# P.V with V stationary in four column groups, O accumulated transposed, and the high parts of P made by ScalarE

### Which function is being tuned?

```python
h = relu(layernorm(x)); x = x + gnn(h, adj)        # phase one: expert matmul, adj matmul, batch norm
h = relu(layernorm(x)); x = x + attention(h, adj)  # phase two
# attention, for each of 32 graphs: N = 256 nodes, D = 512, 16 heads of 32
q, k, v = (split_heads(h @ W.T) for W in (Wq, Wk, Wv))
a = einsum('bhnd,bhmd->bhnm', q, k) * D ** -0.5 + (adj + adj)
row_nonzero = any(a != 0, axis=-1)                 # a row of zeros gives zeros
p = softmax(where(row_nonzero, a, -inf)); p = where(isnan(p), 0, p)
o = einsum('bhnm,bhmd->bhnd', p, v)
out = o.reshape(B, N, D) @ Wo.T
```

### Which lines change?

P.V now has the three bf16 parts of V (32 columns of one head) stationary and P^T moving. The four heads of a quad write to four column groups, so four strips of 32 PSUM partitions, and the twelve terms of a head (two parts of P, two halves of the nodes, three parts of V) accumulate in place in PSUM. O comes out transposed. The row sums come from the accumulator of the exponential on ScalarE. Their inverses are spread over partitions by 32 small matmuls per graph, copied by ScalarE, and VectorE scales 128x512 of O^T twice per graph. ScalarE makes the high part of P; GpSimd makes the low part, and the low part of O^T, which VectorE made before. `ps_r` is new, `ps_g` is no longer used for O, the tiles `y`, `x_in` and `result` have one graph's room instead of two, `pt` has eight slots instead of four and `a` four instead of two.

```diff
-            if not isinstance(g, int) or g > 3:
-                wait_alone(sp, pv_in_psum, g - 3)
+            if h % QUAD == 0 and (not isinstance(g, int) or g >= PT_SLOTS):
+                wait_alone(sp, pv_in_psum, KT * (2 * i + u) + h // QUAD - 1)
...
         def split_prob(i, u, h):
-            wait_past(pool, pt_landed[h % 4], 16 * (H // 4 * (2 * i + u) + h // 4))
-            wait_alone(pool, exp_ready, g + 1)
-            pool.tensor_scalar(prob16[:, h % 4, 0], prob[:, h % 2], 1.0, 1.0, ALU.mult, ALU.mult).then_inc(p_hi_ready, 1)
-            pool.wait_ge(p_hi_ready, g + 1)
+            wait_past(pool, pt_landed[(h - 4) % PT_SLOTS], 16 * (2 * b + h // PT_SLOTS + (h % PT_SLOTS >= 4)))
+            wait_alone(pool, p_hi_act, g + 1)
             pool.tensor_tensor(prob16[:, h % 4, 1], prob[:, h % 2], prob16[:, h % 4, 0], ALU.subtract).then_inc(p_lo_ready, 1)
+        def ot_low(i, u, half):
+            wait_alone(pool, ot_hi_ready, n + 1)
+            pool.tensor_tensor(ot[:, 1, 2 * half:2 * half + 2].rearrange("p k n -> p (k n)"), ot_raw[:, half],
+                               ot[:, 0, 2 * half:2 * half + 2].rearrange("p k n -> p (k n)").bitcast(F32),
+                               ALU.subtract).then_inc(ot_lo_ready, 1)
...
+        def copy_scale(i, u, half):
+            wait_past(act, ot_lo_ready, n - 1)
+            act.wait_ge(scale_in_psum, n + 1)
+            act.activation(ot_raw[:, half], ps_r[:, half], ACT.Copy).then_inc(scale_copied, 1)
         def softmax_exp(i, u, h):
-                op = act.activation(prob[:, h % 2, t], a[:, h % 2, t], ACT.Exp, bias=least[:, h % 4, t:t + 1], scale=-1.0)
+                op = act.activation(prob[:, h % 2, t], a[:, h % AS, t], ACT.Exp, bias=least[:, h % AS, t:t + 1], scale=-1.0,
+                                    accum_out=row_sum[:, u, h // HH, t, h % HH:h % HH + 1])
+        def prob_high(i, u, h):
+            wait_past(act, pt_landed[(h - 4) % PT_SLOTS], 16 * (2 * b + h // PT_SLOTS + (h % PT_SLOTS >= 4)))
+            act.wait_ge(exp_ready, H * b + h + 1)
+            act.activation(prob16[:, h % 4, 0], prob[:, h % 2], ACT.Copy).then_inc(p_hi_act, 1)
...
-        def gather_two(i, u, c):
...
+        def row_scales(i, u, half):
+            dve.reciprocal(row_inv[:, half], row_sum[:, u, half]).then_inc(row_inv_ready, 1)
...
+            dve.scalar_tensor_tensor(out=row_scale[:, half], in0=nonzero[:, u, :, heads], scalar=0.0, in1=row_inv[:, half],
+                                     op0=ALU.is_gt, op1=ALU.mult).then_inc(row_scale_ready, 1)
+        def ot_scaled(i, u, half):
+            dve.wait_ge(scale_copied, n + 1)
             dve.wait_ge(pv_in_psum, 2 * (n + 1))
+            dve.tensor_tensor(ot_raw[:, half], ps_o[:, half], ot_raw[:, half], ALU.mult).then_inc(ot_raw_ready, 1)
...
-            for t in range(NT):
-                c = (2 * t + h % 2) * VW
-                for n, (part, m) in enumerate([(part, m) for part in range(2) for m in range(NT)]):
-                    op = pe.matmul(ps_o[:, h // 2 % 2, c:c + VW], pt[:, h % 4, part, t, m], v[:, u, m, h],
-                                   start=(n == 0), stop=(n == 3))
+            for j in range(QUAD):
+                pe.wait_ge(pt_landed[(QUAD * c + j) % PT_SLOTS], 16 * (2 * b + half + 1))
+            out = slice(c % 2 * N, c % 2 * N + N)
+            terms = [(part, m, w) for part in range(2) for m in range(NT) for w in range(3)]
+            for n, (part, m, w) in enumerate(terms):
+                for j in range(QUAD):
+                    h = QUAD * c + j
+                    op = pe.matmul(ps_o[j * HD:(j + 1) * HD, half, out], v[:, u, m, h, w * HD:(w + 1) * HD],
+                                   pt[:, h % PT_SLOTS, part, :, m], start=(n == 0), stop=(n == len(terms) - 1),
+                                   tile_position=(0, j * HD))
             op.then_inc(pv_in_psum, 1)
-        def transpose_o(i, u, half, last):
...
+        def spread_scales(i, u, half):
+            pe.wait_ge(row_scale_ready, n + 1)
+            for c in range(2):
                 for t in range(NT):
+                    for j in range(QUAD):
+                        op = pe.matmul(ps_r[j * HD:(j + 1) * HD, half, c * N + t * P:c * N + (t + 1) * P],
+                                       row_scale[:, half, t, QUAD * c + j:QUAD * c + j + 1].to_broadcast([P, HD]),
+                                       ident[:], start=True, stop=True, tile_position=(0, j * HD))
+            op.then_inc(scale_in_psum, 1)
...
+            if s in AT_SPREAD:
+                spread_scales(i, u, AT_SPREAD.index(s))
+            if s % H in AT_PV and (head := head_at(i, u, s, last)):
+                times_v(head[0], head[1], head[2] // QUAD)
```

More of the change, by code:

```diff
@@ L44 @@
 HALF = KT // 2
-VW = 3 * HD + 2
+VW = 3 * HD
+HH = H // 2
+QUAD = HPT
+PT_SLOTS = 2 * QUAD
+AS = 4
 LEAD = 4
@@ L253, in _ @@
                     sp.wait_ge(out_t_stored[u], 16 * PAIRS)
[L255 to L260, removed]
+                sp.wait_ge(ht_in_psum, B - 1)
+                sp.dma_start(h[:, 0], x_rows[0]).then_inc(graph_landed[0], 16)
+                sp.wait_ge(out_moments_ready, B - 1)
+                sp.dma_start(out_t[:, 0].rearrange("p k n -> p (k n)"), scratch[0]).then_inc(graph_landed[0], 16)
             @block.gpsimd
@@ L617 @@
 AT_V = {0: (10 + MID, 11 + MID), 1: (12 + MID, 12 + MID)}
-AT_O = (13 + EARLY, 17 + EARLY)
+AT_PV = tuple(QUAD * c + QUAD - 1 for c in range(KT))
+AT_INVERSE = (5, 13)
+AT_SPREAD = (6, 14)
+AT_OT = (8, 16)
 OUT = {"qk3": (6 + EARLY, 6 + MID), "h0": (6 + MID, 7 + MID), "h1": (7 + EARLY, 7 + MID),
-       "qk0": (9 + EARLY, 9 + MID), "v0": (11 + EARLY, 11 + MID), "v1": (12 + EARLY, 12 + MID), "o0": (13 + EARLY, 13 + EARLY),
-       "qk1": (14 + EARLY, 14 + MID), "qk2": (16 + EARLY, 16 + MID), "o1": (17 + EARLY, 17 + EARLY)}
+       "qk0": (9 + EARLY, 9 + MID), "v0": (11 + EARLY, 11 + MID), "v1": (12 + EARLY, 12 + MID),
+       "qk1": (14 + EARLY, 14 + MID), "qk2": (16 + EARLY, 16 + MID)}
 FIRST_V = (-4 + MID, -3 + MID)
@@ L637, in phase_two @@
 def phase_two(nc, ctx, hinted, wait_alone, wait_past, x_rows, adj_rows, scratch, out_rows, attn_hi, attn_lo, ident, ident16,
-              neg_half, bn_apply, x_in, y, landed):
+              neg_half, bn_apply, x_in, h2, y, v_rest, landed):
     def sem(name):
@@ L647, in ps @@
         return ctx.enter_context(nc.psum_tensor(name, shape, dt))
+    v_rest = v_rest.rearrange("p k n -> p (k n)").rearrange("p (t d) -> p t d", t=NT)
     adj_in = sb("adj_in", [P, NT, N])
@@ L662, in phase_two @@
     v = sb("v", [P, 2, NT, H, VW], BF16)
-    v_rest = sb("v_rest", [P, NT, D])
-    a = sb("a", [P, 2, NT, N])
-    least = sb("least", [P, 4, NT])
+    a = sb("a", [P, AS, NT, N])
+    least = sb("least", [P, AS, NT])
     nonzero = sb("nonzero", [P, 2, NT, H])
     prob = sb("prob", [P, 2, NT, N])
+    row_sum = sb("row_sum", [P, 2, 2, NT, HH])
+    row_inv = sb("row_inv", [P, 2, NT, HH])
+    row_scale = sb("row_scale", [P, 2, NT, HH])
     prob16 = sb("prob16", [P, 4, 2, NT, N], F16)
[L669 to L673, removed]
+    pt = sb("pt", [P, PT_SLOTS, 2, NT, NT, P], F16)
+    ot_raw = sb("ot_raw", [P, 2, 2 * N])
     ot = sb("ot", [P, 2, KT, N], F32R)
-    result = sb("result", [P, 2, NT, D])
+    result = sb("result", [P, NT, D])
     ps_g = ps("ps_g", [P, 2, 512])
     ps_s = ps("ps_s", [P, 2, NT, N])
-    ps_o = ps("ps_o", [P, 2, 512])
+    ps_o = ps("ps_o", [P, 2, 2 * N])
+    ps_r = ps("ps_r", [P, 2, 2 * N])
     adj_landed = sem("adj_landed")
-    ones_ready = sem("ones_ready")
     bias_ready = sem("bias_ready")
@@ L707, in phase_two @@
     exp_ready = sem("exp_ready")
-    p_hi_ready = sem("p_hi_ready")
+    p_hi_act = sem("p_hi_act")
     p_lo_ready = sem("p_lo_ready")
-    pt_landed = [sem(f"pt_landed{b}") for b in range(4)]
+    pt_landed = [sem(f"pt_landed{b}") for b in range(PT_SLOTS)]
     pv_in_psum = sem("pv_in_psum")
-    o_raw_ready = sem("o_raw_ready")
+    row_inv_ready = sem("row_inv_ready")
     row_scale_ready = sem("row_scale_ready")
-    o_ready = sem("o_ready")
-    ot_in_psum = sem("ot_in_psum")
+    scale_in_psum = sem("scale_in_psum")
+    scale_copied = sem("scale_copied")
+    ot_raw_ready = sem("ot_raw_ready")
     ot_hi_ready = sem("ot_hi_ready")
@@ L719, in phase_two @@
     result_ready = sem("result_ready")
-    stored = [sem(f"stored{u}") for u in range(2)]
+    stored = [sem(f"stored{t}") for t in range(NT)]
     def head_at(i, u, h, last):
@@ L752, in load @@
             b = 2 * i + u
-            sp.dma_start(y[:, u].rearrange("p k n -> p (k n)"), scratch[b]).then_inc(landed[u], 16)
-            sp.dma_start(x_in[:, u], x_rows[b]).then_inc(landed[u], 16)
+            sp.dma_start(y.rearrange("p k n -> p (k n)"), scratch[b]).then_inc(landed[u], 16)
+            sp.dma_start(x_in, x_rows[b]).then_inc(landed[u], 16)
         def load_adj(i, u):
@@ L770, in _ @@
         load_adj(0, 1)
+        sp.wait_ge(x1_ready, NT)
+        load(0, 1)
```

(124 more changed lines are left out.)

29 lines of the change are left out of this document (11 added, 18 removed).

### Where does the old version spend its time?

The page is one execution under the profiler, slowest core; times in us unless marked ns, Lnnn a source line. Parts: engine busy times, 40 slices in busy tenths (PEclk is TensorE's granted clock), DMA queues, the critical chain, the costliest instruction groups (busy, mean ns, idle before and its releaser), DMA issues.

```text
span 2037.7 us, 49236 instructions
## 1 busy us (share of the span) xinstructions
PE 1773.6 (87%) x14594; PEld 1504.3 (74%) x14594; DVE 1674.8 (82%) x4945; ACT 820.6 (40%) x1937; POOL 1305.3 (64%) x1711
## 2 busy tenths in 40 slices
PE   5999999488888888888888888888888888888887
PEld 4888888477777777777777777777777777777775
DVE  5555555588899989888888888889998989998976
ACT  4555554133343333333333333334343334333332
POOL 3433433367777777777777777777777777777764
PEclk9999999788899998988888888899999899999877
DMA  4444443256565555555555555555555555555544
GB/s 171 144 139 144 139 139 104 73 112 120 120 123 120 121 118 119 118 118 117 118 119 119 117 119 117 118 118 124 119 120 118 119 118 124 119 119 119 119 84 94
DMA packets 599266, 244.48 MB, mean 120 GB/s; under 512 B 545906, under 2 KB 562290, under 8 KB 599154
## 3 DMA queue, kind: packets, MB, share of 16 engines
q1 hardware_dynamic: 599154, 243.38, 52.3%
HBM read 75.52 MB, written 33.55 MB: 54 GB/s over the span
## 4 chain that ended last, share of the span: by engine, by line
DVE 30%; PE 28%; issue 16%; POOL 3%; DVEq 2%; ACT 1%; DMA 0%; POOLq 0%; SPq 0%; ACTq 0%
PE ps_g L1216 10%; PE ps_g L1140 8%; DVE a L1006 6%; DVE nonzero L1014 6%; PE ps_s L1172 5%; DVE row_scale L1027 4%; DVE o_raw L1023 4%; PE ps_o L1187 3%; DVE least L1006 2%; DVE k L989 2%; PE ps_g L1125 2%; DVE q L987 2%; DVE v_rest L994 1%; POOL ln_scale L817 1%; DVE ot L1037 1%
## 5 line engine op out<-in xcount | busy, mean ns | idle before, releaser
L837 POOL TENSOR_TENSOR prob<-prob 128x512 f16<-128x512 f32 x512 | 600.9, 1174 | 44.4 <-issue 1.8
L903 ACT ACTIVATE prob<-a,least 128x256 f32<-128x256 f32 x1024 | 453.7, 502 | 389.5 <-DVE least L1006 388.4
L835 POOL TENSOR_SCALAR prob<-prob 128x512 f16<-128x512 f32 x512 | 316.2, 618 | 401.4 <-ACT prob L903 354.0
L1140 PE MATMUL ps_g<-h2t,attn_hi 128*128 128x256 f32 x2048 | 392.8, 319 | 63.1 <-DVE v_rest L994 46.0
L1140 PEld LDWEIGHTS ps_g<-h2t,attn_hi 128*128 128x128 f32 x2048 | 317.6, 215 | 85.3 <-DVE v_rest L994 50.8
L1006 DVE CUSTOM_DVE_ANT_0 a<-ps_s,bias 128x256 f32<-128x256 f32 x1024 | 370.5, 416 | 8.7 <-issue 3.8
L1014 DVE TENSOR_REDUCE nonzero<-a 128x2 f32<-128x512 f32 x512 | 343.1, 676 | 0.0
L1187 PE MATMUL ps_o<-v,pt 128*128 128x98 bf16 x4096 | 292.8, 220 | 8.9 <-DMA pt<-prob 8.1
L1172 PE MATMUL ps_s<-k,q 32*128 32x256 f32 x3072 | 273.5, 313 | 6.3 <-DVE k L989 2.5
L1187 PEld LDWEIGHTS ps_o<-v,pt 128*128 128x128 f16 x4096 | 224.7, 105 | 72.3 <-issue 52.9
L1172 PEld LDWEIGHTS ps_s<-k,q 32*128 32x128 f32 x3072 | 217.9, 202 | 47.2 <-issue 24.5
(11 more groups left out here) (110 smaller groups left out, 2566.8 us busy)
## 6 DMA issues: line engine op xcount, KB each, us to landing
x_in<-in_x SPq DMA_DIRECT2D x32, 512.0 KB, 4.4
out_t_scratch<-out_t SPq DMA_DIRECT2D x32, 512.0 KB, 3.0
h<-in_x SPq DMA_DIRECT2D x32, 512.0 KB, 5.5
out_t<-out_t_scratch SPq DMA_DIRECT2D x32, 512.0 KB, 4.4
out<-result SPq DMA_DIRECT2D x64, 256.0 KB, 2.3
adj_t_in<-in_adj_t SPq DMA_DIRECT2D x32, 256.0 KB, 3.3
adj_in<-in_adj SPq DMA_DIRECT2D x32, 256.0 KB, 5.6
pt<-prob SPq DMA_TRANSPOSE x512, 3.1
```

The source lines that it names most:

```text
L835: pool.tensor_scalar(prob16[:, h % 4, 0], prob[:, h % 2], 1.0, 1.0, ALU.mult, ALU.mult).then_inc(p_hi_ready, 1)
L837: pool.tensor_tensor(prob16[:, h % 4, 1], prob[:, h % 2], prob16[:, h % 4, 0], ALU.subtract).then_inc(p_lo_ready, 1)
L903: op = act.activation(prob[:, h % 2, t], a[:, h % 2, t], ACT.Exp, bias=least[:, h % 4, t:t + 1], scale=-1.0)
L1140: op = pe.matmul(ps_g[:, QK_BANK[t], w * N:(w + 1) * N], (attn_hi, attn_lo)[s][:, w * KT + k, t * P:(t + 1) * P], h2t[:, m, k], start=((s, ...
```

### How long did it take before?

| | |
|---|---|
| median of 3 runs | 2038.4 us (2038.18 to 2039.16) |
| the profiled execution: its own time, its span | 2039.51 us, 2037.7 us |
| TensorE matmul busy (mean granted clock 0.919 of full speed) | 1773.6 us, 87% |
| VectorE busy | 1674.8 us, 82% |
| ScalarE busy | 820.6 us, 40% |
| GpSimd busy | 1305.3 us, 64% |
| chain that ended last | VectorE 30%, TensorE 28%, issue 16%, GpSimd 3% |
| P.V matmuls (line 1187) | 4096, busy 292.8 us |
| GpSimd high part of P (line 835), low part (line 837) | 512 each, 316.2 us and 600.9 us |
| transposing DMAs of P | 512, 3.1 us from issue to landing |

### What happened to the run time?

The edit cost 3.3% of the run time.

The changed kernel takes 2105.4 us (median of 4 runs, 2098.6 to 2112.2) against 2038.8 us before: a ratio of 1.033, interval 1.029 to 1.036. It is slower, although every engine but ScalarE is less busy.

The account below looks back on a forecast made before the run. VectorE was taken as the nearest bound before, TensorE after: 46.5 us per graph instead of about 50.8, so 32 x 4.3 = 138 us saved, plus a little for fewer projection-bank conflicts, giving about 1890 us, range 1800 to 1975.

Parts of the forecast that it names:

- The step that failed: Attention phase: most of TensorE's waits, some 6 us per graph and mostly behind VectorE, go; 46.5 us per graph results.
- TensorE's work: Attention phase: TensorE's busy time stays at 45 us per graph under the new form of P.V.
- VectorE's relief: Attention phase: VectorE sheds 16.8 us per graph and gains 2.7, falling from 45 to about 31 us.
- Rival of the forecast: P.V: column groups do not overlap, 23 us instead of 6 to 7, kernel near 2300 us; slower overall had 0.14.
- The forecast's 0.12 us for one: P.V: one matmul of 256 columns alone costs about 0.12 us.
- its own row: Profile row behind the P.V matmul price: two matmuls of 512 columns take 0.56 us.
- the 6 to 7 forecast: P.V: with four column groups overlapping nearly fully, 48 rounds cost about 6 to 7 us per graph, as before.
- Spreading the scales: Scaling of O: spreading matmuls replace the transposes of O on TensorE at about 1 us more.
- ScalarE had the room: ScalarE takes 16 conversions, at most 16 us on top of 20 us per graph, which fits.

### Why was the prediction wrong?

**Slower, not faster.** The forecast was 1890 us (1800 to 1975), from a graph time of 46.5 us; measured were 2105 us and 53.2 us per graph.

**The step that failed.** The forecast said that TensorE's busy time per graph stays at 45 us "but most of its waits go", because they were waits behind VectorE and VectorE would lose a third of its load; it left 1.5 us of them. The waits did not go, they grew from 6.3 to 9.1 us per graph. They are round trips: TensorE fills a bank of PSUM, the memory it writes to, ScalarE copies the high part out, VectorE the remainder, and only then can TensorE use the bank or the result. Such a wait is the length of the trip less what TensorE has to do meanwhile. The forecast looked only at the length.

**TensorE's work held by a cancellation.** It was 44.6 us per graph before and 44.1 after, as forecast, but the forecast had no term for the clock. The mean granted clock rose from 0.92 to 0.96, worth about 2 us per graph by the estimate from the shares of the two levels, and the work itself grew by about 1.5 us. That the two cancelled was luck.

**The main cause.** The kernel before had heads of P.V and transposes of O, pieces of 0.4 us, standing in those trips. The change merged P.V into four blocks of 1.42 us in slots 3, 7, 11 and 15, outside two of the trips, and deleted the transposes. VectorE, 64% busy, then began the remainder of V 0.03 us after ScalarE's copy where it had begun 1.2 us after it (one graph of each kernel), but TensorE stood idle just as long: 1.4 us in a graph for the remainder of V and 1.5 us for k. The proof: with only the third and fourth block moved, to slots 13 and 16 where these waits were, the kernel took 1953.6 us in place of 2105.4, and both waits were gone. That is 152 us, more than twice the loss of 67 us. Of the 5.0 us per graph that it gave back, 3.6 are waits; the rest fits the clock, which rose from 0.96 to 0.99.

**What the waits grew by.** Those two waits alone grew little, from 2.5 to 2.8 us per graph; they were to shrink and did not. New are 1.0 us for transposed P, ahead of the third block, which is gone too with the blocks moved, and 0.9 us for the low part of O, which the change gave to GpSimd and which no run took back. The wait around the transposes of h, the layer norm's result, was 3.2 us per graph before, half of all, and is 3.7 us for the scales after. It did not hang on VectorE's load: in the kernel before without the scaling of O, VectorE's busy time fell from 45.9 to 37.0 us per graph, and it was 3.7 us. The trip there goes over the layer norm's steps on GpSimd, for whose result VectorE itself idles 1.3 us. The forecast counted it among the waits that go.

**VectorE's relief was real.** In the kernel before, with only the scaling of O left out (about 9 us of VectorE per graph), the time fell from 2038.6 to 1942.3 us. So the idea that VectorE's load held TensorE back was right for the other half of the waits, and about 96 us could be had there; the change lost them by emptying the trips. VectorE's busy time fell from 45.9 to 34.0 us per graph (458.9 and 339.6 us in ten graphs), a little less than the 45 to 31 forecast. The forecast took the 608 ns of each of the two scaling instructions as VectorE's work. They last 0.17 and 0.29 us where no GpSimd instruction was in their way, and the rest of the time they stand behind GpSimd (the rows are in the last part).

**Column groups.** Rival of the forecast: they do not overlap, with about 2300 us. They do: 48 matmuls in 1.42 us, 118 ns for four, as long as one 256-column matmul on the whole array (six in 0.72 us, 120 ns each). The forecast's 0.12 us for one was right, though its own row, two of 512 columns in 0.56 us, gives 0.14. On the upper clock level four blocks take 5.7 us, a little under the 6 to 7 forecast. The Trainium skill, "TensorE: Matmul & The Clock Gate", section "Measured speedup vs the span model", has 2.38 times for three column tiles of 512 columns; this case's trace shows about four times for four tiles of 256 columns. No run here has the page's case.

**Spreading the scales was mis-sized.** The forecast had about 1 us per graph over the transposes of O. By the starts the spreading takes 2.4 us per graph, the transposes took 0.9: 1.5 us more. With the spreading cut to one matmul per half the kernel took 2056.5 us: 49 us, or 1.5 us per graph. The wait of 3.5 us ahead of it is mostly not its own: with the inverse sums made one slot earlier it turned into 1.9 us for the layer norm and a longer wait for P, and the kernel took 2094.6 us.

**ScalarE had the room.** The forecast put it at 36 us per graph at most; it is 33.8 (338.1 in ten graphs). A conversion cost 0.63 us and not 1.0, and 6.1 us per graph for reading the accumulator, which the forecast left out, took up much of that margin. With the high part of P given back to GpSimd the kernel took 2101.5 us, the same.

**What stays open.** Even the kernel with the blocks moved, at 1953.6 us, is 64 us over the forecast. Its trace has 3.6 us per graph in front of the spreading and 0.9 us for the low part of O from GpSimd. An attempt on the first, with a block and a spreading ahead of the transposes of h, lowered the waits by about 1.2 us per graph, and the time stayed at 1959.1 us with the clock back at 0.96. Whether another order has both was not tried. What draws the lower clock is open as well: idle time alone does not order the kernels, since the kernel before waits less per graph than the changed one (6.3 and 9.1 us) and has the lower mean clock (0.92 and 0.96). The parts measured do not add up to the whole in a simple way, since each was taken out of a different kernel.

### What carries over to other kernels?

In a kernel like this one, whose matmul engine waits for round trips through other engines, small independent matmuls are the filling of those waits, and their place can be worth more than their price. Before merging or deleting such pieces, look in the timeline at what stands between the last write of a bank and the wait for its copy-out, and put the merged block exactly there. A lighter engine in the trip shortens the wait only if the trip is still filled; compute the new wait as trip less filling, per wait, before counting an engine's saved busy time as a gain.

### What did the runs show of the hardware?

- Four column groups of 32 columns, 128 rows each, with different moving operands, run at the pace of one: 118 ns for four matmuls of 256 fp16 columns, against 120 ns for one of 256 columns on the whole array.
- Taking the accumulator from an exponential costs ScalarE a second instruction of 190 ns per 128x256, 194.1 us in the whole kernel. Taking 323 us of other work off ScalarE did not change the time.
- A VectorE instruction with two SBUF operands waited for the GpSimd instruction that was running. The scale step on 128x4 elements took 0.16 to 1.15 us before. Between 1000 and 1500 us it ran 79 times: ten times GpSimd's instruction ended within 0.1 us of its start, and it took 0.16 to 0.17 us; the other 69 times it ended 0.01 to 0.03 us after GpSimd's. On 128x16 in the changed kernel, with GpSimd idle beside it, it takes 0.18 us. Two of the cases before:

```profile
1214.39 1.13 POOL L828 TENSOR_TENSOR v<-v_rest,v 128x512 bf16<-128x512 f32 x1
1214.42 1.13 DVE L1027 SCALAR_TENSOR_TENSOR row_scale<-nonzero,row_sum 128x4 f32<-128x4 f32 x1
```

```profile
1205.09 0.62 POOL L835 TENSOR_SCALAR prob<-prob 128x512 f16<-128x512 f32 x1
1205.62 0.17 DVE L1027 SCALAR_TENSOR_TENSOR row_scale<-nonzero,row_sum 128x4 f32<-128x4 f32 x1
```

- The Trainium skill, "SBUF — State Buffer", section "SBUF: two separate sides", names a port pair that a VectorE instruction with two SBUF inputs and a GpSimd instruction that reads SBUF take in turn, each for its whole length. The trace agrees, with the 1.13 us against 0.17 us just shown.
- An idle stretch of 3.4 to 3.5 us ahead of the spreading is followed by the lower clock at some times and not at others. Between 1000 and 1600 us the spreading after it ran wholly on the upper level (1.08 us long) in 3 of 12 graphs of the changed kernel, and in 10 of 13 with the two blocks moved. In the changed kernel the spreading at 1223.24 has a granted clock of 0.50 and takes 1.87 us to the next start (first line); with the blocks moved, the one at 1205.58, after an idle time of 3.39 us, runs at 1.00 and takes 1.01 us (second line, a stretch around it). In the kernel before, the clock is at 0.92 though no idle time listed above is over 2.0 us.

```profile
1223.20:1225.10 1.90, 1.86 (x32) 1.51 (x32) 1.83 (x9) 1.02 (x4) 0.00 (x0) 0.50 0.72 138
```

```profile
1205.00:1210.00 5.00, 4.42 (x100) 3.60 (x100) 3.92 (x16) 2.96 (x9) 1.16 (x1) 1.00 0.27 52
```
